# Transposed v through the PSUM ring of recurrence and output, with accumulations and convolutions in another order

### What does this kernel compute?

```python
qkvz = hidden_states @ W_qkvz
mixed = silu(conv(q, k, v))              # causal, 4 taps, along the tokens
state = state * exp(g_last) + k_scaled.T @ vn     # chunk by chunk
out = inter + attn @ vn
x = core * silu(z)
x = x * rsqrt(mean(x * x) + EPS) * norm_weight
return x @ W_out
```

### What was edited?

The four transposes of v move from `ring_a` to jobs of `ring_b`, which now has 60 jobs in a pass instead of 56 (the transposes for head 0 come before the first pass, as four jobs ahead). In TensorE's order the first transpose follows the second output product, the other three stand before the last one, and the third and fourth q/k projections of head n+2 are put before and after the third product. VectorE takes the first convolution, two accumulations, two convolutions, the last accumulation and the last convolution; ScalarE's copies of v and its silus are moved accordingly.

```diff
-QKJ, VJ, TR_QK, GRAM, TR_V, ZJ, JOBS_A = 0, 8, 12, 16, 28, 44, 24
+QKJ, VJ, TR_QK, GRAM, ZJ, JOBS_A = 0, 4, 8, 12, 36, 20
-RECUR, OUTPUT, JOBS_B = 20, 50, 56
+RECUR, OUTPUT, JOBS_B, FIRST_B = 20, 50, 60, 4
...
-XTJ = [RJ["local", CH - 1] - 2, RJ["local", CH - 1] - 1, OUTPUT + 1, OUTPUT + 4]
-OUTJ = [OUTPUT, OUTPUT + 2, OUTPUT + 3, OUTPUT + 5]
+TVJ = [OUTPUT + 3, OUTPUT + 6, OUTPUT + 7, OUTPUT + 8]
+def xt_job(n, c):
+    return (RJ["local", CH - 1] - 2, RJ["local", CH - 1] - 1, OUTPUT + 1, OUTPUT + (5 if n < NK - 1 else 4))[c]
+def out_job(n, c):
+    return OUTPUT + ((0, 2, 4, 9) if n < NK - 1 else (0, 2, 3, 5))[c]
...
+        def of_v(h, i):
+            return (h - 1, TVJ[i]) if h else (0, i - FIRST_B)
...
# TensorE
-            def v_by_token(h):
-                for i in range(4):
-                    free_a(pe, h, TR_V, i)
-                    pe.wait_ge(s["act_done"], h * 8 + (7 if i < 2 else 8))
+            def v_by_token(h, i):
+                n, j = of_v(h, i)
+                free_b(pe, n, j)
+                pe.wait_ge(s["act_done"], h * 8 + (7 if i < 2 else 8))
...
-                qk = [lambda j=j: proj(n + 2, j) for j in range(4)] if most else []
+                qk = [lambda j=j: proj(n + 2, j) for j in range(2)] if most else []
...
                 output(n, 0)
                 gated_by_channel(n, 2)
                 output(n, 1)
-                for do in qk[2:4]:
-                    do()
+                if more:
+                    v_by_token(h, 0)
+                if most:
+                    proj(n + 2, 2)
                 output(n, 2)
+                if most:
+                    proj(n + 2, 3)
                 gated_by_channel(n, 3)
                 if more:
-                    v_by_token(n + 1)
+                    for i in range(1, 4):
+                        v_by_token(h, i)
                 output(n, 3)
...
# ScalarE
                 out_by_channel(n, 2)
                 out_square(n, 3)
+                if more:
+                    v_by_token(h, 0)
                 if most:
                     tap(n + 2, 2)
+                    decays(n + 2, 2)
                     tap(n + 2, 3)
-                    decays(n + 2, 2)
                     decays(n + 2, 3)
                 out_by_channel(n, 3)
+                if more:
+                    for i in range(1, 4):
+                        v_by_token(h, i)
                 if most:
-                    silu(n + 2, 0)
-                    silu(n + 2, 1)
-                if more:
-                    v_by_token(h)
-                if most:
-                    silu(n + 2, 2)
-                    silu(n + 2, 3)
+                    for j in range(4):
+                        silu(n + 2, j)
...
# VectorE
                 accumulate(n, 0)
                 if most:
                     conv(n + 2, 0)
-                    conv(n + 2, 1)
                 accumulate(n, 1)
-                if most:
-                    conv(n + 2, 2)
                 accumulate(n, 2)
                 if most:
+                    conv(n + 2, 1)
+                    conv(n + 2, 2)
+                accumulate(n, 3)
+                if most:
                     conv(n + 2, 3)
-                accumulate(n, 3)
```

More of the change, by code:

```diff
@@ L26 @@
 LN_EPS, RMS_EPS, L2_EPS = 1e-5, 1e-6, 1e-6
-QKJ, VJ, TR_QK, GRAM, TR_V, ZJ, JOBS_A = 0, 8, 12, 16, 28, 44, 24
-FILL_AT = {(VJ, 0): 8, (VJ, 1): 9, (VJ, 2): 10, (VJ, 3): 11, (TR_QK, 0): 12, (TR_QK, 1): 13, (TR_QK, 2): 14, (TR_QK, 3): 15}
-RECUR, OUTPUT, JOBS_B = 20, 50, 56
+QKJ, VJ, TR_QK, GRAM, ZJ, JOBS_A = 0, 4, 8, 12, 36, 20
+RECUR, OUTPUT, JOBS_B, FIRST_B = 20, 50, 60, 4
 STEP_AT = {"x16": 0, "u32": 4, "x32": 8, "u64": 10, "x64": 12, "u128": 16}
@@ L66, with job_a @@
 RJ = recurrence_jobs()
-XTJ = [RJ["local", CH - 1] - 2, RJ["local", CH - 1] - 1, OUTPUT + 1, OUTPUT + 4]
-OUTJ = [OUTPUT, OUTPUT + 2, OUTPUT + 3, OUTPUT + 5]
-def job_a(h, kind, i, at=None):
-    j = kind + i if at is None else at
+TVJ = [OUTPUT + 3, OUTPUT + 6, OUTPUT + 7, OUTPUT + 8]
[3 more added lines that the diff above has]
+    return OUTPUT + ((0, 2, 4, 9) if n < NK - 1 else (0, 2, 3, 5))[c]
+def job_a(h, kind, i):
+    j = kind + i
     if h == 0:
-        j += {QKJ: 8, VJ: 12}.get(kind, 0)
+        j += {QKJ: 4, VJ: 12}.get(kind, 0)
     if h == NK - 1:
-        j -= {TR_V: 4, ZJ: 16}.get(kind, 0)
+        j -= {ZJ: 16}.get(kind, 0)
     return j
@@ L207, in filled_a @@
         def filled_a(eng, h, kind, i):
-            eng.wait_ge(s["filled_a"], h * JOBS_A + job_a(h, kind, i, FILL_AT.get((kind, i))) + 2)
+            eng.wait_ge(s["filled_a"], h * JOBS_A + job_a(h, kind, i) + 2)
         def drained_from_a(eng, h, kind, i):
@@ L216, in filled_b @@
         def filled_b(eng, n, j):
-            eng.wait_ge(s["filled_b"], n * JOBS_B + j + 2)
+            eng.wait_ge(s["filled_b"], FIRST_B + n * JOBS_B + j + 2)
         def drained_from_b(eng, n, j):
-            eng.wait_ge(drained_b[j % 4], n * (JOBS_B // 4) + j // 4 + 2)
+            eng.wait_ge(drained_b[j % 4], (FIRST_B + n * JOBS_B + j) // 4 + 2)
         def free_b(eng, n, j):
-            eng.wait_ge(drained_b[j % 4], n * (JOBS_B // 4) + j // 4 + 1)
+            eng.wait_ge(drained_b[j % 4], (FIRST_B + n * JOBS_B + j) // 4 + 1)
+        def of_v(h, i):
+            return (h - 1, TVJ[i]) if h else (0, i - FIRST_B)
         def tap_of(t, h, j):
@@ L263, in load_z @@
             def load_z(h):
-                filled_b(sp, h - 1, OUTJ[3])
+                filled_b(sp, h - 1, out_job(h - 1, 3))
                 sp.dma_start(Wz[:], columns(h, 2 * D + R * D, R * D)).then_inc(s["wz_loaded"], 16)
@@ L619, in qk_by_token @@
                 mm.then_inc(s["filled_a"], 1)
-            def v_by_token(h):
-                for i in range(4):
-                    free_a(pe, h, TR_V, i)
-                    pe.wait_ge(s["act_done"], h * 8 + (7 if i < 2 else 8))
[L626 to L630, removed]
+            def v_by_token(h, i):
+                n, j = of_v(h, i)
+                free_b(pe, n, j)
+                pe.wait_ge(s["act_done"], h * 8 + (7 if i < 2 else 8))
+                for t in range(4):
+                    u, r = 2 * i + t // R, t % R
+                    b, c = u // CH, u % CH
+                    mm = pe.transpose(ring_b[j % 4][:, t * P:(t + 1) * P], yv[:, r * B + b, c * P:(c + 1) * P], ident[:])
+                mm.then_inc(s["filled_b"], 1)
             def of_unit(h, u):
@@ L700, in gated_by_channel @@
             def gated_by_channel(n, c):
-                free_b(pe, n, XTJ[c])
+                j = xt_job(n, c)
+                free_b(pe, n, j)
                 pe.wait_ge(s["x_scaled"], n * CH + c + 1)
@@ L706, in gated_by_channel @@
                         at = b * R + r
-                        mm = pe.transpose(ring_b[XTJ[c] % 4][:, at * P:(at + 1) * P], core[:, (b * CH + c) * R + r], ident[:])
+                        mm = pe.transpose(ring_b[j % 4][:, at * P:(at + 1) * P], core[:, (b * CH + c) * R + r], ident[:])
                 mm.then_inc(s["filled_b"], 1)
@@ L713, in output @@
                     pe.wait_ge(s["wo_loaded"], (n + 1) * 16)
-                free_b(pe, n, OUTJ[c])
-                drained_from_b(pe, n, XTJ[c])
+                j = out_job(n, c)
+                free_b(pe, n, j)
+                drained_from_b(pe, n, xt_job(n, c))
                 for b in range(B):
                     for r in range(R):
-                        mm = pe.matmul(ring_b[OUTJ[c] % 4][:, b * 256:(b + 1) * 256],
+                        mm = pe.matmul(ring_b[j % 4][:, b * 256:(b + 1) * 256],
                                        xT[:, (c * B + b) * R + r], Wo[:, r], start=(r == 0), stop=(r == R - 1))
@@ L754, in body @@
                 z = [lambda g=g: z_by_token(n, g) for g in range(4)]
-                qk = [lambda j=j: proj(n + 2, j) for j in range(4)] if most else []
+                qk = [lambda j=j: proj(n + 2, j) for j in range(2)] if most else []
                 recur(n, 0, parity, z[0:2])
                 recur(n, 1, parity, z[2:4])
-                recur(n, 2, parity, qk[0:2])
+                recur(n, 2, parity, qk)
                 def turned():
@@ L788, in _ @@
                 proj(1, j)
-            v_by_token(0)
+            for i in range(4):
+                v_by_token(0, i)
             for pair in range((NK - 2) // 2):
@@ L888, in square, with v_by_token @@
                 a.activation(sq[:, i % 2], ring_a[i][:], ACT.Square).then_inc(s["sq_done"], 1)
-            def v_by_token(h):
+            def v_by_token(h, i):
+                n, j = of_v(h, i)
                 a.wait_ge(s["k_length_done"], h + 1)
[L893 to L896, removed]
+                filled_b(a, n, j)
+                for x_ in range(2):
+                    u = 2 * i + x_
                     t = a.activation(v[:, u * R:(u + 1) * R].rearrange("p r d -> p (r d)"),
-                                     ring_a[i][:, (u % 2) * 256:(u % 2 + 1) * 256], ACT.Copy, scale=k_length[:, u:u + 1])
```

(20 more changed lines are left out.)

### What does the profiler show before the change?

How to read it: one execution, slowest core, us unless ns; L and a number is a source line. 1 busy time by engine, 2 the same in 40 slices (tenths; PEclk the granted TensorE clock), 3 DMA queues, 4 the chain that set the end, 5 groups by cost and what they waited for, 6 DMA issues and landing times.

```text
span 1369.2 us, 26165 instructions
## 1 busy us (share of the span) xinstructions
PE 1202.0 (88%) x9720; PEld 913.6 (67%) x9720; DVE 994.7 (73%) x2385; ACT 716.1 (52%) x1632; POOL 388.1 (28%) x424
## 2 busy tenths in 40 slices
PE   5679898989898998989898989898989897948995
PEld 3348686867676776868685858686868676835553
DVE  5867787878878777777777777777778776364445
ACT  2556556565657565665665656566565754321110
POOL 2313242333333232423242423232423313230000
PEclk9869999999999999999999999999999999787998
DMA  2330202112121202020303030202112111300100
GB/s 57 85 78 9 69 18 46 41 22 65 16 71 17 66 16 68 17 70 9 78 9 78 9 77 10 70 17 63 24 35 53 16 24 19 92 1 0 46 23 31
DMA packets 173293, 55.30 MB, mean 40 GB/s; under 512 B 108304, under 2 KB 173072, under 8 KB 173168
## 3 DMA queue, kind: packets, MB, share of 16 engines
q1 hardware_dynamic: 173168, 53.62, 16.7%
HBM read 46.11 MB, written 7.47 MB: 39 GB/s over the span
## 4 chain that ended last, share of the span: by engine, by line
PE 58%; DVE 35%; issue 2%; ACT 2%; POOL 1%; SPq 1%; DMA 0%; POOLq 0%; DVEq 0%; ACTq 0%
DVE yqk L1141 10%; PE bank L598 9%; PE bank L609 8%; DVE yv L1141 6%; PE bank L656 5%; PE bank L819 5%; DVE prod L1196 5%; PE bank L642 5%; PE bank L672 4%; PE bank L718 3%; PE bank L686 3%; PE bank L695 3%; PE bank L581 2%; DVE ublk L1199 2%; PE bank L584 2%; PE bank L569 2%
## 5 line engine op out<-in xcount | busy, mean ns | idle before, releaser
L425 POOL TENSOR_TENSOR dec<-dec,below 128x1024 f32<-128x1024 f32 x32 | 75.0, 2366 | 343.7 <-DMA dec<-decay_rows 343.7
L1141 DVE SCALAR_TENSOR_TENSOR yv<-bank,convT,yv 128x511 f32<-128x511 f32 (+2 forms) x192 | 140.2, 744 | 39.3 <-ACT yv L865 34.8
L457 POOL TENSOR_TENSOR Xm<-Xm,gz 128x512 f32<-128x512 f32 x64 | 82.8, 1294 | 289.5 <-DVE Xm L1276 194.7
L1141 DVE SCALAR_TENSOR_TENSOR yqk<-bank,convT,yqk 128x511 f32<-128x511 f32 (+2 forms) x192 | 141.8, 747 | 6.5 <-ACT yqk L865 2.0
L718 PE MATMUL bank<-Wo,xT 128*128 128x256 f32 x512 | 137.1, 417 | 0.9 <-ACT xT L961 0.9
L598 PE MATMUL bank<-xnT,Wqk 128*128 128x512 f32 x256 | 119.5, 601 | 8.7 <-DVE yv L1141 8.7
L598 PE MATMUL bank<-xnT,Wv 128*128 128x512 f32 x256 | 124.6, 622 | 2.5 <-DVE attn L1177 2.2
L609 PE MATMUL bank<-Wz,xnT 128*128 128x256 f32 x512 | 122.5, 383 | 0.0
L718 PEld LDWEIGHTS bank<-Wo,xT 128*128 128x128 f32 x512 | 106.3, 216 | 22.5 <-issue 7.8
L629 PE MATMUL bank<-ident,yv 128*128 128x128 f32 x256 | 54.8, 354 | 73.9 <-DVE yqk L1141 73.9
L865 ACT ACTIVATE yv<-bank,convT 128x512 f32<-128x512 f32 x64 | 43.9, 687 | 126.3 <-PE bank L598 126.3
(11 more groups left out here) (178 smaller groups left out, 2557.5 us busy)
## 6 DMA issues: line engine op xcount, KB each, us to landing
dec<-decay_rows SPq DMA_DIRECT2D x32, 512.0 KB, 6.4
Wqk<-L_attn_W_qkvz_dram SPq DMA_DIRECT2D x16, 256.0 KB, 7.9
Wv<-L_attn_W_qkvz_dram SPq DMA_DIRECT2D x16, 256.0 KB, 2.8
Wz<-L_attn_W_qkvz_dram SPq DMA_DIRECT2D x16, 256.0 KB, 3.0
Wo<-L_attn_W_out_dram SPq DMA_DIRECT2D x16, 256.0 KB, 3.2
raw_blocks<-nmat SPq DMA_DIRECT2D x128, 16.0 KB, 1.7
nblk<-raw_blocks SPq DMA_DIRECT2D x16, 128.0 KB, 2.0
inv_blocks<-tblk SPq DMA_DIRECT2D x16, 128.0 KB, 1.7
```

Of the source, the lines that this page charges most:

```text
L425: po.tensor_tensor(rows, rows, below[:].unsqueeze(1).to_broadcast([P, M // 2, P]), ALU.add).then_inc(s["masked"], 1)
L457: po.tensor_tensor(by_chunk(core, c), by_chunk(core, c), by_chunk(gz, c), ALU.mult).then_inc(s["x_gated"], 1)
L1141: t = d.scalar_tensor_tensor(y_[:, back:], ring_a[j % 4][:, 0:S - back], tap_of(TAPS - 1 - back, h, j), y_[:, back:], ALU.mult, ALU.add)
```

### How long did it take before?

| What | Value |
| --- | --- |
| Median of 3 runs | 1372.68 us (1368.58 to 1373.21) |
| The profiled execution's own time | 1370.93 us |
| Span of its trace | 1369.2 us |
| TensorE (PE) busy | 1202.0 us, 88% |
| VectorE (DVE) busy | 994.7 us, 73% |
| ScalarE (ACT) busy | 716.1 us, 52% |
| GpSimd (POOL) busy | 388.1 us, 28% |
| Chain that ended last | PE 58%, DVE 35% |
| Mean granted clock of TensorE | 0.929 |

### What did the forecast say?

The prediction took TensorE waiting for VectorE as the limit: 6.1 us gained less 1.8 us returned is 4.3 us, taken as 4.7 us a pass; fourteen passes give 66 us, 1372.7 - 66 = 1307 us, 8 in 10 between 1288 and 1338 us.

### What happened to the run time?

The kernel now needs 4.9% less time.

The changed kernel takes 1305.03 us (median of 4 runs, 1303.35 to 1305.64) against 1372.49 us before: a ratio of 0.951, 95% interval 0.950 to 0.953, or 67.5 us less. The prediction was 1307 us.

What follows compares the result with a forecast made beforehand.

Steps and rivals of the forecast that it cites:

- the path behind them: From the last output product's end to VectorE's next v convolution: predicted 4.3 us, where it was 2.5 us before.
- The waits of the transposes: TensorE's v transposes waiting for q/k convolutions: 1.14, 2.17 and 1.71 us, together 5.02 us a pass, expected to go.
- The last output product: End of TensorE's output products: about 6.1 us earlier, from 5.02 us of waits and 1.08 us of slow product.
- The time from there to the next v convolution: 0.7 us accumulation, 2.3 us convolution, then 0.6 and 0.7 us: 4.3 us, estimated, against 2.5 us before.
- A pass was to gain 4.7 us: Per pass: about 6.1 - 1.8 = 4.3 us, raised to 4.7 us; 66 us over fourteen passes.
- 0.4 us were allowed without a row: Per pass: "a little more" than 4.3 us if TensorE's own work hides part of what comes back, giving 4.7 us.
- the transposes leave the convolutions' banks: v transposes move to banks emptied by ScalarE copies and accumulations, so the 5.02 us a pass of waits goes.
- The way to a slower kernel: Output products stall on accumulations and carry ScalarE along: say 6 us a pass back, near 1386 us; slower: chance 0.05.

### Why the number was right, and which step of the reasoning was not

Before the change TensorE stood in its own order behind VectorE: its transposes of v waited 73.9 us over the run for q/k convolutions, and the output product behind them came late and ran at a lower clock (0.60 of full speed from the last transpose to the product's end). The main cause of the 67.5 us is that these waits went: TensorE's idle time fell by 45.8 us, and its busy time for the same instructions by 20.1 us, while its mean granted clock rose from 0.929 to 0.959. The forecast had the waits and the path behind them right. It did not see which part of the change removes them, and its number came as close as it did partly by luck.

- The waits of the transposes, 5.02 us a pass, were to go. They did: 0.0 us is left. (The forecast let each of the four transposes wait; in the pass that it read, the first one did not.) The output products and the q/k transposes took on 22.4 us and 5.7 us of new waiting over the run.
- The last output product was to end 6.1 us earlier in a pass. Counted from the first accumulation it ends 5.7 us earlier (9.0 instead of 14.7 us).
- The time from there to the next v convolution was to grow from 2.5 to 4.3 us, since the silus and a convolution now stand in between. It is 4.2 us. That this stands in ScalarE's queue was shown by moving the four silus behind the first taps and copies of the next pass: 1290.1 us instead of 1305.0 us.
- A pass was to gain 4.7 us, in fourteen passes 66 us. The thirteen full ones gained 4.62 us each on average (71.79 to 67.17 us). Of the 4.7 us, 4.3 us were worked out, and 0.4 us were allowed without a row for work that TensorE hides. Measured, the v convolution starts 3.95 us earlier (13.24 instead of 17.19 us after the first accumulation), and a pass at full clock is 5.2 us shorter: behind that convolution VectorE no longer waits 0.97 us for TensorE's small matmuls. Against this, six of the thirteen passes were about 1.4 us longer than the others, at a lower clock (0.97 on average), which was not forecast. These two met near 4.7 us; that is luck.
- That the waits go because the transposes leave the convolutions' banks is the step that does not hold as told. With the move alone, every order as before, the kernel took 1358.5 us: the transposes then waited 54.5 us for accumulations that stand behind the same convolutions. The three engines' new orders, put on top of the move, brought the other 53.4 us. With the old banks and only another order (last product ahead of three transposes, first accumulation ahead of four convolutions, the others behind) it took 1313.8 us. So order brings most of the gain, and the move is not even needed for most of it. The forecast did name the new order, as what puts the accumulations ahead of most convolutions, but gave it no share of its own; with VectorE's order alone put back the changed kernel took 1327.4 us. ScalarE's new order was never taken back by itself, so its share stays open.
- Spreading the transposes and projections between the products was not counted either. Undone alone, it cost 14.4 us (1319.4 us), though the transposes of v did not wait then either, and the last product and the next v convolution came 1.9 and 0.6 us sooner than in the changed kernel. The trace of that run puts the loss at a 1.5 us wait of a q/k transpose later in the pass and at a granted clock of 0.65 around it; eleven of its thirteen full passes took 68.3 us. Why the lower clock sets in there, and in only six of thirteen passes of the changed kernel, was not isolated.
- The way to a slower kernel, products and turned outputs stalled by accumulations that stand late, is real, though the change mostly avoids it (its products wait 10.3 us in the run for accumulations): an order with all four convolutions ahead of the first accumulation, in the old banks, made TensorE wait 90.3 us for that accumulation and took 1416.0 us.

The Trainium skill, in "PSUM — Partial Sum Buffer", section "Engine vs sequencer instructions", says that ScalarE's and VectorE's queues are strictly first in, first out, and that matmuls start and complete in program order. The traces agree: the wait moved with whatever stood ahead in VectorE's list, a convolution (73.9 us) or an accumulation behind it (54.5 us).

"Perfetto Trace Analysis" of the Trainium skill, section "Matmuls", advises to rotate independent groups through different banks so that their evacuation overlaps. Here other banks for the transposes, with nothing else changed, were worth 1.0%.

### What carries over to other kernels?

When an engine waits for a buffer, look at what stands ahead of the release in the releasing engine's list: another buffer only helps if its release comes earlier in that list, and a reorder can do it without another buffer. Put first what releases the waiting engine soonest (here the accumulations), and move ready work (an output product, a projection) into the gap that remains. Then follow the end of the gap to the next engine's queue: the four silus ahead of the tap were the next limit, worth 14.9 us. And read TensorE's clock beside the waits: more than half of that gain is that long passes at a lower clock went (an estimate: six passes of about 1.4 us each, 8.6 us).

### What did the runs show of the hardware?

The same waits need not cost the same. In the changed kernel two passes had equal waits of TensorE (1.1, 0.9 and 0.6 us); one kept a granted clock of 1.00 and took 66.52 us, the other had 0.66 in the five microseconds after the 1.1 us of waits and took 67.99 us. What made the difference was not isolated. With the four silus moved into the next pass, the 1.1 us became 0.6 us and the thirteen full passes all lay between 65.99 and 66.01 us. With the transposes in the other ring and every order as before, the output product behind two transposes that had waited 2.17 us took 3.62 us at a granted clock of 0.50, where the same product of that run took 1.89 us at 1.00.
